# Two adaLN layers on eight cores: unread TensorE products from the start, first loads reordered, layer 0's modulation in two parts, the scale of q in the exponential

## The chip, the cores and the metric

One Trainium2 chip, eight cores, no communication between them. Each core takes one of four sequences and gives one half of its tokens; both cores of a sequence compute layer 0 for all 512 tokens. A run's time is that of its slowest core, in device microseconds; what is given for a kernel is the median of its runs. On each core TensorE (PE in the profile) multiplies matrices, VectorE (DVE), ScalarE (ACT) and GpSimd (POOL) work element by element, and SyncE (SP) issues the DMA loads.

## The reference, cut to what matters

Two layers, each an adaLN block: a modulation vector of six parts from a small input `c`, a layernorm scaled and shifted by two of the parts, an attention whose result is gated by a third, and the same again with a mixture of experts. The stretch in question is the start of layer 0:

```
mod = (silu(c) @ wmod).reshape(B, 6, 1, 128)
sa, ca, ga, sb, cb, gb = six parts of mod
ga = (2 * (ga >= 0) - 1) * max(|ga|, 0.25)         # gb likewise
h = layernorm(x) * (1 + ca) + sa
q = (h @ Wq) * 8 ** -0.25 ; k = (h @ Wk) * 8 ** -0.25     # 16 heads of 8
attn = softmax(causal(q @ k.T))
x = x + ga * ((attn @ (h @ Wv)) @ Wo)
```

For one core x is 128 features by 512 tokens, c one column of 128, wmod 128 by 768. The two factors on q and k make one factor of 8 ** -0.5 on the scores, called SCALE in the code.

## The kernel before, in words

The program is a row of blocks; in a block each engine runs its own list of instructions in order, they wait for each other on semaphores, and all engines leave a block together. The order of the work is written out by hand; there is no planner. The first block is layer 0's first layernorm (`add_layernorm`, name ln0a), the second its causal attention (`add_causal_attention`). Behind them come the experts, a second layernorm pair and layer 1.

**Loads.** SyncE issues all first loads from `load_first` (L1790 to L1800), one behind the other on one queue: c, the identity, x transposed (xT), all of wmod, the remaining constants, all query and key weights (wqk), wv, wo, layer 1's c and wmod, flags. The weights of the experts follow in the attention block.

**Layernorm block.** TensorE turns x's four tiles of 128 tokens (L193) as soon as xT is there. VectorE takes statistics of each tile (L236, L239), ScalarE the square root (L215), VectorE the reciprocal and the normalised tiles (L242, L245), in two halves of two tiles. TensorE turns the tiles back (L201). ScalarE writes h, scaled and shifted by two columns of the modulation (L224). Between the two sets of turns, TensorE's hook `middle` runs `Modulation.multiply` (L90): it waits for all of wmod and makes six products, each with a one-column right side; in float32 a product is two records in the trace. `Modulation.finish` on VectorE (from L96) then copies the six columns, adds 1 to the gains and bounds the gates, seven small operations. ScalarE starts with Silu of c (L84), loads the table for Sqrt and uses it once (L212), then waits for the statistics; after the square roots it rounds three constants to bf16 (L1877) and loads the table for Exp (L218). GpSimd sets buffers, then waits for all attention weights and multiplies the query weights by SCALE (L1886).

**Attention block.** `before` on TensorE waits for the attention weights, projects queries and keys of head groups 0 and 1 (L452, L457, 128x512 each) and makes the scores of group 0 (L480, with the mask in L484), three unread products behind each. ScalarE rounds each projection (L601, L606), VectorE stacks it (L653, L661), then takes the scores' maxima (L672). Periods 0 to 4 follow: in period p TensorE makes the key scores of group p in 12 steps (L506), and beside them the scores of group p + 1, projections of group p + 2 and the values of group p - 1. ScalarE takes the exponentials (L614), which carry no factor, since the queries have it already. Bank 7 of PSUM holds the turned maxima, and later the projections of group 2.

**Unread products.** `keep_clock` (L67) makes products of a buffer of zeros whose result nobody reads, 128x256 in bf16. `idle_products` of a layernorm says how many stand ahead of the first turns, ahead of the second turns, and behind each half of those; ln0a has none before.

## Time and profile before

| | |
|---|---|
| time, median of 3 runs | 278.37 us (277.85 to 281.79) |
| the profiled execution | 279.33 us; span of its slowest core, core 1, 277.5 us (others 275.2 to 276.5) |
| TensorE busy | 249.2 us, 90% of the span |
| VectorE, ScalarE, GpSimd busy | 174.9, 145.6, 131.0 us |
| loads | 13.02 MB, mean 47 GB/s |

Times below are microseconds from the span's start on the core named, unless they are marked ns. A row of the timeline gives start, duration, engine, line, operation, the tile written and the tiles read, shapes and how many were merged; the bracket gives how long the engine was idle just before and what ended that. An engine name with q is an instruction of its sequencer, such as the issue of a load.

### The profile page before, as it was taken

To read this page: it belongs to the slowest core of one execution; us is meant where nothing else is said; L and a number is where in the kernel's file an instruction comes from. 1 tells how busy PE (TensorE), PEld (TensorE's weight loads), DVE (VectorE), ACT (ScalarE), POOL (GpSimd) and SP (SyncE) were. 2 spreads that over 40 slices of the span, in tenths; PEclk is the share of its full clock that TensorE was granted. 3 is DMA by queue.
4 is the path that set the end of the run, shared out by engine and by line. 5 is a ranking of instruction groups with operands and counts; after the bars stand their busy time and mean duration, and the time that the engine had idled before them with its cause. 6 is when DMAs were issued, how large, how long until landed. Compare 5 with 4: busy or idle time off the path is not lost. (4 is left out here: it accounts for less than half of the span.)

```text
span 277.5 us, 4835 instructions; the slowest of 8 cores (275.2 to 277.5 us)
## 1 busy us (share of the span) xinstructions
PE 249.2 (90%) x1671; PEld 188.9 (68%) x1671; DVE 174.9 (63%) x421; ACT 145.6 (52%) x272; POOL 131.0 (47%) x192
## 2 busy tenths in 40 slices
PE   1599788899999869999978999999999999799996
PEld 1435654556556548888855677789989885599894
DVE  0528564675521689999985696878768562571663
ACT  4530363445483455545634856765646556578900
POOL 9523979768951059960062278548866400000000
PEclk9999999999999999999999999999999999999999
DMA  6575041402200043200010800000000000000000
GB/s 118 162 187 167 6 148 41 150 4 78 78 7 2 0 151 93 81 0 1 2 38 30 293 1 0 1 2 0 2 2 2 0 2 0 2 0 2 1 0 19
DMA packets 6055, 13.02 MB, mean 47 GB/s; under 512 B 1808, under 2 KB 3472, under 8 KB 5904
## 3 DMA queue, kind: packets, MB, share of 16 engines
q1 hardware_dynamic: 6032, 12.72, 15.5%
q8 instruction: 13, 0.21, 0.3%
q14 instruction: 10, 0.08, 0.1%
HBM read 12.59 MB, written 0.13 MB: 46 GB/s over the span
## 5 line engine op out<-in xcount | busy, mean ns | idle before, releaser
L614 ACT ACTIVATE cau_pT<-ps 128x512 f32<-128x512 f32 (+1 forms) x48 | 24.4, 528 | 29.7 <-PE ps L508 29.3
L672 DVE TENSOR_REDUCE cau_negmax<-ps 128x2 f32<-128x256 f32 (+3 forms) x32 | 25.6, 821 | 12.0 <-PE ps L484 11.8
L1186 DVE CUSTOM_DVE_ANT_0 ps<-ps,rel_diag 128x512 f32<-128x512 f32 x32 | 22.3, 700 | 15.4 <-PE ps L900 14.0
L1090 ACT ACTIVATE rel_probs<-ps,rel_negmax 128x512 f32<-128x512 f32 x32 | 21.9, 689 | 11.7 <-DVE rel_negmax L1186 11.2
L1865 POOL TENSOR_TENSOR up_lo<-raw,up_hi 128x512 fp32r<-128x512 f32 (+1 forms) x18 | 24.1, 1340 | 1.4
L1095 ACT COPY rel_pT<-ps 128x512 f32<-128x512 f32 x31 | 18.1, 583 | 11.8 <-PE ps L981 11.8
L1480 PE MATMUL ps<-h_hi,up_hi 128*128 128x512 f32 (+1 forms) x68 | 23.6, 346 | 0.0
L1482 PE MATMUL ps<-h_hi,up_lo 128*128 128x512 f32 (+1 forms) x68 | 23.0, 338 | 0.0
L1481 PE MATMUL ps<-h_lo,up_hi 128*128 128x512 f32 (+1 forms) x68 | 23.0, 338 | 0.0
L67 PE MATMUL ps<-idle 128*128 128x256 bf16 x130 | 18.5, 273 | 1.6 <-DVE ln_modulated L342 1.2
L981 PE MATMUL ps<-const,rel_probs 128*128 128x128 f32 x128 | 19.2, 274 | 0.1
L1555 ACT CAST m_hid_hi<-m_hidden 128x512 fp32r<-128x512 f32 x17 | 10.6, 621 | 13.6 <-DVE m_hidden L1598 11.1
L1652 PE MATMUL ps<-m_hidden,down 128*128 128x256 f32 x64 | 16.7, 383 | 0.6 <-DVE m_hidden L1715 0.6
L946 PE MATMUL ps<-pe,rel_g 128*128 128x132 f32 x128 | 17.2, 276 | 0.0
L981 PEld LDWEIGHTS ps<-const,rel_probs 128*128 128x128 f32 x128 | 14.6, 140 | 2.1 <-issue 0.5
L946 PEld LDWEIGHTS ps<-pe,rel_g 128*128 128x128 f32 x128 | 15.6, 190 | 0.2
L67 PEld LDWEIGHTS ps<-idle 128*128 128x128 bf16 x130 | 12.2, 99 | 4.8 <-DVE ln_modulated L342 1.8
L1715 DVE TENSOR_TENSOR m_hidden<-ps,m_acts 128x512 f32<-128x512 f32 x16 | 11.0, 692 | 6.9 <-PE ps L1669 5.6
L1856 POOL CAST up_hi<-raw 128x512 fp32r<-128x512 f32 (+1 forms) x18 | 11.9, 659 | 5.2 <-DMA raw<-in_up 3.6
L1340 POOL MEMSET r_stack<- 128x512 f32 (+1 forms) x2 | 0.8, 418 | 28.3 <-POOLq L167 28.3
L1578 DVE TENSOR_TENSOR m_hid_lo<-m_hidden,m_hid_hi 128x512 fp32r<-128x512 f32 x17 | 13.4, 790 | 1.1
L1480 PEld LDWEIGHTS ps<-h_hi,up_hi 128*128 128x128 f32 x68 | 12.8, 189 | 1.3
(303 smaller groups left out, 675.9 us busy)
## 6 DMA issues: line engine op xcount, KB each, us to landing
raw<-in_up SPq DMA_DIRECT2D x8, 512.0 KB, 4.2
down<-in_down SPq DMA_DIRECT2D x1, 2176.0 KB, 9.5
wqk<-in_wqk SPq DMA_DIRECT2D x2, 512.0 KB, 6.1
raw<-in_down SPq DMA_DIRECT2D x2, 512.0 KB, 3.6
wmod<-in_wmod SPq DMA_DIRECT2D x2, 384.0 KB, 7.3
const_own<-in_own SPq DMA_DIRECT2D x1, 522.0 KB, 5.3
raw<-in_pe SPq DMA_DIRECT2D x1, 512.0 KB, 3.2
raw<-in_wp SPq DMA_DIRECT2D x1, 512.0 KB, 4.0
```

Of the source, the lines that this page charges most:

```text
L67: pe.matmul(bank[:, 0:TQ], k["idle"][:, 0:P], k["idle"], start=True, stop=True, skip_group_check=True)
L614: act.activation(pT[:, (g * HG + h) % NPT, kind * T:kind * T + w], exp_bank(n)[:, 0:w], ACT.Exp).then_inc(exp_ready, 1)
L672: ve.tensor_reduce(negmax[:, i, col:col + QW + 1:QW], ps[:, first:first + 2, 0:(i + 1) * P], AX_X, ALU.max, negate=True).then_inc(max_read ...
L946: mm = pe.matmul(DIAG[:, i, m * REG:(m + 1) * REG], g32[n % 3][:, lo:lo + P], pe_32[:, m, keys], start=True, stop=True, skip_group_check=True)
L981: tr = pe.transpose(bank[:, jj * TQ + i * P:jj * TQ + (i + 1) * P], probs[:, n % 2, i, j * P:(j + 1) * P], k["ident"])
L1090: act.activation(probs[:, n % 2, i, :], S(i), ACT.Exp, bias=negmax[:, n, i:i + 1], scale=-1.0).then_inc(exp_ready, 1)
L1095: act.copy(pT[:, n % NPT, 2 * half:2 * half + 2, :].rearrange("p j q -> p (j q)"), TURN).then_inc(copied, 1)
L1186: ve.tensor_tensor_reduce(S(i), S(i), diag_of(n, i), -1.0, -NEG, ALU.add, ALU.min, negmax[:, n, i:i + 1]).then_inc(max_ready, 1)
L1480: pe.matmul(out, w_hi, h_hi, start=True, stop=False, skip_group_check=True)
L1481: pe.matmul(out, w_hi, h_lo, start=False, stop=False, skip_group_check=True)
L1482: return pe.matmul(out, w_lo, h_hi, start=False, stop=True, skip_group_check=True)
L1865: pool.tensor_tensor(parts[n][1][:, to], src, rounded.bitcast(F32), ALU.subtract).then_inc(raw_split, 1)
```

## The change

It does seven things. TensorE begins with 22 unread products, and makes 10 more behind the first turns, 4 behind the two modulation products, and 4 and 8 behind the second turns' halves. The first loads come in another order, wmod and wqk each in two parts: identity, xT, c, the first two sixths of wmod, group 0 of wqk, constants, the rest of wqk, wv, wo, the rest of wmod, then as before. Only shift and gain (`multiply_scales`, `finish_scales`) are made in the layernorm block, VectorE's part of it between its two halves of normalised tiles; the other four products (`multiply(pe, 2)`) and VectorE's arithmetic for them (`finish_rest`) come in the attention's period 0, and the projection of group 2 waits for them. The first projections wait for group 0's weights alone, the next two for the rest. ScalarE rounds the constants at the start of the attention block, and loads the table for Exp there, after the fourth rounding. GpSimd no longer scales the query weights; the exponential gets SCALE as its factor. Two buffers now share memory with others (`gate_diag` with the gated output weights, `early` with xP), and wmod stays until the attention ends.

```
...
+    def multiply_scales(self, pe, scales_loaded):
+        pe.wait_ge(scales_loaded, 16)
+        pe.wait_ge(self.silu_ready, 1)
+        for j in range(2):
+            mm = pe.matmul(self.psum[:, j:j + 1], self.wmod[:, j * D:(j + 1) * D], self.sil[:], start=True, stop=True, skip_group_check=True)
+        mm.then_inc(self.scales_made, 1)
+
+    def finish_scales(self, ve):
+        ve.wait_ge(self.scales_made, 1)
+        ve.tensor_copy(self.mod[:, 0:1], self.psum[:, 0:1]).then_inc(self.scales_ready, 1)
+        ve.tensor_scalar(self.mod[:, 1:2], self.psum[:, 1:2], 1.0, None, ALU.add).then_inc(self.scales_ready, 1)
+
+    def finish_rest(self, ve):
+        mod, sign, size, step = self.mod, self.sign, self.size, self.step
+        ve.wait_ge(self.made, 1)
+        ve.tensor_copy(mod[:, 2:6], self.psum[:, 2:6]).then_inc(step, 1)
...
-    def multiply(self, pe):
+    def multiply(self, pe, first=0):
...
-        for j in range(6):
+        for j in range(first, 6):
...
@@ add_layernorm, VectorE @@
             for c in range(2):
+                if c == 1:
+                    begin("vector_between", ve)
                 std_ready.wait(ve, c + 1)
...
@@ add_causal_attention @@
                 if g >= 2:
                     pe.wait_ge(qmax_ready, g - 1)
                     pe.wait_ge(k_stacked, g)
+                    pe.wait_ge(start["modulation"].ready, 1)
...
             def before():
-                pe.wait_ge(start["loaded"], start["loaded_count"])
+                pe.wait_ge(start["first_loaded"], 16)
                 project_queries(0)
                 project_keys(0)
+                pe.wait_ge(start["loaded"], 48)
                 project_queries(1)
                 project_keys(1)
+                pe.wait_ge(start["rounded"], 2)
...
                         key_scores(p, u)
+                    if p == 0 and u == 0:
+                        start["modulation"].multiply(pe, 2)
...
-                act.activation(pT[...], exp_bank(n)[:, 0:w], ACT.Exp).then_inc(exp_ready, 1)
+                act.activation(pT[...], exp_bank(n)[:, 0:w], ACT.Exp, scale=SCALE).then_inc(exp_ready, 1)
...
             def before():
+                start["round"](act)
                 for g in range(2):
                     round_queries(g)
                     round_keys(g)
+                load_table(act, k, ACT.Exp)
...
             def before():
+                ve.wait_ge(start["constants"], 16)
                 stack_queries(0)
...
+                    if p == 0 and s == 1:
+                        start["modulation"].finish_rest(ve)
...
@@ load_first @@
-            sp.dma_start(cvec[0][:], a["c0"]).then_inc(c_loaded, 16)
             sp.dma_start(k["ident"], a["const"][:, com["ident"]]).then_inc(x_loaded, 16)
             sp.dma_start(xT[:], a["xT"]).then_inc(x_loaded, 16)
-            sp.dma_start(wmod0[:], a["wmod0"]).then_inc(mod_loaded[0], 16)
+            sp.dma_start(cvec[0][:], a["c0"]).then_inc(c_loaded, 16)
+            sp.dma_start(wmod0[:, 0:2 * D], a["wmod0"][:, 0:2 * D]).then_inc(scales_loaded, 16)
+            sp.dma_start(wqk[0][:, :, 0], wqk0[:, :, 0]).then_inc(first_loaded, 16)
             sp.dma_start(const[:, P:], a["const"][:, P:]).then_inc(const_loaded, 16)
-            sp.dma_start(wqk[0][:], a["wqk0"].rearrange("p (m g n) -> p m g n", m=2, g=NG)).then_inc(attn_loaded[0], 16)
+            sp.dma_start(wqk[0][:, :, 1:NG], wqk0[:, :, 1:NG]).then_inc(attn_loaded[0], 16)
             sp.dma_start(wv[0][:], a["wv0"]).then_inc(attn_loaded[0], 16)
             sp.dma_start(wo[0][:], a["wo0"]).then_inc(attn_loaded[0], 16)
+            sp.dma_start(wmod0[:, 2 * D:], a["wmod0"][:, 2 * D:]).then_inc(mod_loaded[0], 16)
...
-            pool.wait_ge(attn_loaded[0], 48)
-            pool.tensor_scalar(wqk[0][:, 0], wqk[0][:, 0], SCALE, None, ALU.mult)
...
+                def begin_tensor(pe):
+                    pe.wait_ge(fixed_ready, 2)
+                    keep_clock(pe, k, ps[:, 6, :], 22)
...
+                def scales(pe):
+                    keep_clock(pe, k, ps[:, 6, :], 10)
+                    mod0.multiply_scales(pe, scales_loaded)
...
+                              scales_ready=mod0.scales_ready, idle_products=(0, 4, 4, 8),
...
```

## Rows read from the trace of the kernel before

**Rows 1.** Spans and mean granted TensorE clock of cores 0 and 1.

```profile
core 0: 276.5 us, clock 1.000
core 1: 277.5 us, clock 1.000
```

**Rows 2.** Timeline of core 1, the slowest, 0 to 16 us, all engines.

```profile
0.95 0.06 DVE L1870 MEMSET eps<- 128x1 f32 x1
...
1.64 0.42 SPq L1792 DMA_DIRECT2D xT<-in_xT  x1
2.11 0.43 SPq L1793 DMA_DIRECT2D wmod<-in_wmod  x1
...
2.88 0.20 ACT L84 ACTIVATE mod_silu<-c 128x1 f32<-128x1 f32 x1 [0.86 <-DMA c<-in_c]
...
3.11 1.28 ACT L212 ACT_TABLE_LOAD   x1
...
4.40 0.20 ACT L212 ACTIVATE ln0a_idle<-eps 128x1 f32<-128x1 f32 x1
...
6.14 1.12 PE L193 MATMUL ps<-const,xT 128*128 128x128 f32 x4 [6.14 <-DMA xT<-in_xT]
...
7.42 0.29 ACT L215 ACTIVATE ln0a_std<-ln0a_moments,eps 128x2 f32<-128x2 f32 x1 [2.81 <-DVE ln0a_moments L239]
...
8.90 0.73 DVE L245 TENSOR_SCALAR ln0a_norm<-ps,ln0a_moments,ln0a_rstd 128x128 f32<-128x128 f32 x2
...
9.33 2.72 PE L90 MATMUL ps<-mod_silu,wmod 128*128 128x1 f32 x12 [2.08 <-DMA wmod<-in_wmod]
...
10.19 0.70 ACT L1877 CAST const_bf<-const 128x128 bf16<-128x128 f32 x3 [1.88 <-DMA const<-in_const]
...
11.92 1.51 POOL L1886 TENSOR_SCALAR wqk<-wqk 128x512 f32<-128x512 f32 x1 [2.39 <-DMA wo<-in_wo]
...
13.12 1.02 ACT L224 ACTIVATE h<-ps,mod 128x256 f32<-128x256 f32 x2 [0.74 <-DVE mod L105]
...
14.44 2.04 PE L452 MATMUL ps<-h,wqk 128*128 128x512 f32 x2 [1.43 <-PEq L167]
```

**Rows 3.** Timeline of core 1, 14 to 42 us: the first scores.

```profile
20.59 0.38 PE L480 MATMUL ps<-cau_kst,cau_qst 32*128 32x256 f32 x2
```

**Rows 4.** Timeline of core 7, TensorE, 5 to 21 us.

```profile
13.07 2.04 PE L452 MATMUL ps<-h,wqk 128*128 128x512 f32 x2 [1.76 <-PEq L167]
...
16.61 1.11 PE L452 MATMUL ps<-h,wqk 128*128 128x512 f32 x2
...
18.51 0.38 PE L480 MATMUL ps<-cau_kst,cau_qst 32*128 32x256 f32 x2
```

**Rows 5.** Timeline of core 0, TensorE, 5 to 21 us.

```profile
5.51 1.11 PE L193 MATMUL ps<-const,xT 128*128 128x128 f32 x4 [5.51 <-DMA xT<-in_xT]
...
13.09 2.05 PE L452 MATMUL ps<-h,wqk 128*128 128x512 f32 x2 [1.76 <-PEq L167]
...
19.18 0.38 PE L480 MATMUL ps<-cau_kst,cau_qst 32*128 32x256 f32 x2
```

**Rows 6.** Timeline of core 1, TensorE, 142 to 145 us: unread products later.

```profile
142.44 1.47 PE L67 MATMUL ps<-idle 128*128 128x256 bf16 x12
144.53 0.72 PE L67 MATMUL ps<-idle 128*128 128x256 bf16 x5 [0.61 <-DVE ln_modulated L342]
```

**Rows 7.** DMA issue at 4.70 us, core 1: KB, us from issue to landing.

```profile
c<-in_c SPq DMA_DIRECT2D x1, 0.5 KB, 6.7
```

**Rows 8.** Instruction groups, ScalarE, 20 to 90 us: busy us, mean ns | idle before.

```profile
L614 ACT ACTIVATE cau_pT<-ps 128x512 f32<-128x512 f32 x32 | 18.8, 599 | 26.5 <-PE ps L508 26.2
...
L606 ACT ACTIVATE cau_khi<-ps,const 128x512 fp32r<-128x512 f32 x3 | 2.1, 688 | 3.8 <-PE ps L457 3.8
```

**Rows 9.** Timeline of core 1, 14 to 42 us: period 0.

```profile
33.08 0.48 PE L506 MATMUL ps<-cau_qmax,up_hi 128*128 128x384 f32 x2 [0.42 <-ACT cau_pT L614]
...
34.26 0.96 DVE L672 TENSOR_REDUCE cau_negmax<-ps 128x2 f32<-128x768 f32 x1 [2.32 <-PE ps L484]
```

More of the change, by code:

```diff
@@ L80, in __init__ @@
         self.silu_ready, self.made, self.step, self.ready = (nc.alloc_semaphore(f"{name}_{n}") for n in ("silu_ready", "made", "step", "ready"))
+        self.scales_made, self.scales_copied, self.scales_ready = (nc.alloc_semaphore(f"{name}_{n}") for n in ("smade", "scopied", "sready"))
     def silu(self, act):
@@ L84, in silu @@
         act.activation(self.sil[:], self.c, ACT.Silu).then_inc(self.silu_ready, 1)
-    def multiply(self, pe):
+    def multiply_scales(self, pe, scales_loaded):
[12 more added lines that the diff above has]
+        ve.tensor_copy(mod[:, 2:6], self.psum[:, 2:6]).then_inc(step, 1)
+        ve.wait_ge(step, 1)
+        gates, gain = mod[:, 2::3], mod[:, 4:5]
+        ve.tensor_scalar(sign[:], gates, 0.0, 2.0, ALU.is_ge, ALU.mult).then_inc(step, 1)
+        ve.tensor_scalar(size[:], gates, -1.0, None, ALU.mult).then_inc(step, 1)
+        ve.tensor_scalar(gain, gain, 1.0, None, ALU.add).then_inc(step, 1)
+        ve.wait_ge(step, 4)
+        ve.scalar_tensor_tensor(out=size[:], in0=size[:], scalar=0.25, in1=gates, op0=ALU.max, op1=ALU.max).then_inc(step, 1)
+        ve.wait_ge(step, 5)
+        ve.scalar_tensor_tensor(out=gates, in0=sign[:], scalar=-1.0, in1=size[:], op0=ALU.add, op1=ALU.mult).then_inc(self.ready, 1)
+    def multiply(self, pe, first=0):
         pe.wait_ge(self.loaded, self.all_loaded)
         pe.wait_ge(self.silu_ready, 1)
-        for j in range(6):
+        for j in range(first, 6):
             mm = pe.matmul(self.psum[:, j:j + 1], self.wmod[:, j * D:(j + 1) * D], self.sil[:], start=True, stop=True, skip_group_check=True)
@@ L219, in _ @@
             if scales_ready is not None:
-                act.wait_ge(scales_ready, 1)
+                act.wait_ge(scales_ready, 2)
             if not by_vector:
@@ L613, in exp @@
                 w = WIDTHS[kind]
-                act.activation(pT[:, (g * HG + h) % NPT, kind * T:kind * T + w], exp_bank(n)[:, 0:w], ACT.Exp).then_inc(exp_ready, 1)
+                act.activation(pT[:, (g * HG + h) % NPT, kind * T:kind * T + w], exp_bank(n)[:, 0:w], ACT.Exp, scale=SCALE).then_inc(exp_ready, 1)
             def copy_out(g):
@@ L1297, in __init__ @@
         self.xT, self.xP, self.k = xT, xP, k
-        self.early = ctx.enter_context(nc.sbuf_tensor("sel_early", [P, T], F32))
         self.reversed = ctx.enter_context(nc.sbuf_tensor("sel_rev", [P, TQ], F32))
@@ L1302, in select @@
     def select(self, ve):
-        ve.tensor_scalar(self.early[:], self.xT[:], self.k["early"], None, ALU.mult).then_inc(self.scaled, 1)
+        ve.tensor_scalar(self.xP[:], self.xT[:], self.k["early"], None, ALU.mult).then_inc(self.scaled, 1)
         ve.wait_ge(self.scaled, 1)
@@ L1306, in select @@
             tokens = slice(half * TQ, (half + 1) * TQ)
-            ve.scalar_tensor_tensor(out=self.xP[:, tokens], in0=src, scalar=self.k["late"], in1=self.early[:, tokens],
+            ve.scalar_tensor_tensor(out=self.xP[:, tokens], in0=src, scalar=self.k["late"], in1=self.xP[:, tokens],
                                     op0=ALU.mult, op1=ALU.add).then_inc(self.ready, 1)
@@ L1902, in build_program @@
             output0 = Output(nc, layer0, "cau", wo[0][:], T, 2)
+            wmod0 = layer0.enter_context(nc.sbuf_tensor("wmod0", [P, 6 * D], F32))
+            mod0 = Modulation(nc, layer0, "mod0", cvec[0][:], wmod0, mods[0], mod_loaded[0], ps[:, 7, :], (c_loaded, 16))
             with nc.sbuf_tensor("h0", [P, T], F32) as h0:
-                with nc.sbuf_tensor("wmod0", [P, 6 * D], F32) as wmod0, ExitStack() as inner:
-                    mod0 = Modulation(nc, inner, "mod0", cvec[0][:], wmod0, mods[0], mod_loaded[0], ps[:, 7, :], (c_loaded, 16))
-                    def begin_scalar(act):
-                        mod0.silu(act)
-                        act.wait_ge(fixed_ready, 2)
-                    def wait_tile(pe, t):
-                        if t == 0:
-                            pe.wait_ge(x_loaded, 32)
-                    add_layernorm(nc, "ln0a", ln_sems, banks_of(ps, T), xT[:], h0[:], T, mod(0, 1), mod(0, 0), k, tile_ready=wait_tile,
-                                  scales_ready=mod0.ready, next_act=ACT.Exp,
-                                  first={"sync": lambda sp: load_first(sp, wmod0), "scalar": begin_scalar, "vector": prepare_constants, "gpsimd": prepare_attention},
-                                  middle={"tensor": mod0.multiply, "vector": mod0.finish, "scalar": round_constants})
@@ new lines, in begin_scalar, with wait_tile @@
+                def begin_scalar(act):
+                    mod0.silu(act)
+                    act.wait_ge(fixed_ready, 2)
+                def begin_tensor(pe):
+                    pe.wait_ge(fixed_ready, 2)
+                    keep_clock(pe, k, ps[:, 6, :], 22)
+                def wait_tile(pe, t):
+                    if t == 0:
+                        pe.wait_ge(x_loaded, 32)
+                def scales(pe):
+                    keep_clock(pe, k, ps[:, 6, :], 10)
+                    mod0.multiply_scales(pe, scales_loaded)
@@ new lines, in build_program @@
+                add_layernorm(nc, "ln0a", ln_sems, banks_of(ps, T), xT[:], h0[:], T, mod(0, 1), mod(0, 0), k, tile_ready=wait_tile,
+                              scales_ready=mod0.scales_ready, idle_products=(0, 4, 4, 8),
+                              first={"sync": lambda sp: load_first(sp, wmod0), "tensor": begin_tensor, "scalar": begin_scalar, "vector": prepare_constants,
+                                     "vector_between": mod0.finish_scales, "gpsimd": prepare_attention},
+                              middle={"tensor": scales})
@@ L1919, in build_program @@
                 banks, handover = add_causal_attention(nc, ps, xT, xP, h0, vall, wqk[0], wv[0][:], output0, mod(0, 2), k, keys, selection, raw_split,
-                                                       {"sync": load_background, "loaded": attn_loaded[0], "loaded_count": 48, "flags": (late_loaded, 16 * 11)},
+                                                       {"sync": load_background, "loaded": attn_loaded[0], "first_loaded": first_loaded, "flags": (late_loaded, 16 * 11), "constants": const_loaded,
+                                                        "round": round_constants, "rounded": rounded, "modulation": mod0},
```

7 lines of the change are left out of this document (4 added, 3 removed).

## The prediction, written before the changed kernel was run

> **What bounds the kernel now.** I read the cores first, then the timeline of the opening microseconds, then the same stretch on other cores. The slowest core spans 277.5 us with a mean granted clock of 1.000 [rows 1]. A clock at full all along is not what the opening's records show, so the rates below are taken from durations. The order there, on the slowest core [rows 2]: xT lands and the transposes start at 6.14; VectorE ends the last normalisation at 9.63 (8.90 + 0.73); TensorE could turn the tokens back then, but it has begun the six modulation products at 9.33, when wmod landed, and they hold it for 2.72 us. VectorE's seven small operations on them take from 12.05 to 13.1, ScalarE writes h from 13.12 to 14.14, and the first projection starts 0.30 later, at 14.44. Four projections then run until the first scores at 20.59 [rows 3]. So TensorE idles or runs at half rate on the path for 20 us.
>
> That the projections run at half rate is seen on core 7 [rows 4]: the first pair takes 13.07 to 16.61, 3.54 us, the second pair, of the same shapes, 16.61 to 18.51, 1.90 us. Of the two levels, 1.2 and 2.4 GHz, the first pair shows the lower. TensorE had worked nearly without a gap for 3.5 us there; on cores 0 and 1 nearly all four stay slow: 6.09 and 6.15 us [rows 2, 3, 5].
>
> What comes after the first scores is the same length on each core: 276.5 - 19.18 = 257.3 us on core 0, 277.5 - 20.59 = 256.9 on core 1 [rows 1, 3, 5]. A core that starts 1.4 us later ends about that much later, so time taken out of the opening stays out.
>
> **Which time the sum starts from.** The profiled execution took 279.33 us with core 1 as its slowest, whose wmod was late: TensorE waited for it until 9.33. The median run, 278.37, is 0.96 below, and core 0 spans 1.0 less than core 1. I take core 0 for the median run and core 1 as the control.
>
> **The change, step by step, on core 0.**
>
> *xT one place earlier.* c's issue goes from ahead of it to behind it; an issue takes 0.47 (1.64 to 2.11 [rows 2]). xT lands at 5.51 - 0.47 = 5.04 [rows 5].
>
> *22 unread products.* They wait for eps's memset (0.95 + 0.06 [rows 2]) and so start near 1.05. At full rate 12 take 1.47 and 5 take 0.72 [rows 6], 0.107 each, so 22 are 2.4 us at full rate, 4.7 at half: TensorE is free between 3.4 and 5.8, and the transposes, queued behind, start between 5.04 and 5.8. How early the clock rises under them no row shows. After the start of steady work it rose 3.5 us later on core 7, some 5 later on core 1; from 1.05 that is 4.5 to 6.3, so I take transposes at 5.6, half rate till about 6.3 and full rate from there. This step costs 0.1 against 5.51.
>
> *c behind xT.* Silu now waits for c at xT's landing, since a 0.5 KB load issued behind the large ones took 6.7 us [rows 7], where the first one, with nothing ahead, had landed at 2.88 [rows 2]. Queued behind it on ScalarE: Silu 0.20, the Sqrt table 1.28, the dummy Sqrt 0.20, with gaps 1.72 us, and the first std, which is wanted 1.28 after the transposes start (6.14 to 7.42 [rows 2]). Core 0: c at 5.15, free at 6.9, wanted at 6.9: nothing. Core 1: c at 5.8, free at 7.5, transposes at 5.75, wanted at 7.05: 0.45 late. Bounds: c two issues later than now, 3.8, no cost (no gain either, since the transposes wait for xT); at 6.7 after an issue at 1.64, 8.3, and 3.1 late. I take ring order, just behind xT.
>
> *Ten products, two scales, VectorE's two operations.* After the transposes come 10 products and 4 records of two products: at half rate 1.12 + 2.1 + 4/12 of 2.72, to 9.7; with the clock up at 6.3, to about 8.1. VectorE reaches the scales 0.9 before the second pair of normalisations ends, at 8.2. Their weights, 128 KB behind 320 KB, land by about a third of what wmod took after xT: 5.04 + 1.1 at most. So no wait; 0.3 for the two operations (seven take 1.07, 12.05 to 13.12 [rows 2]). From transposes to the last normalisation is 3.49 us now (6.14 to 9.63) and 3.8 after: 9.4.
>
> *Out of the path:* four modulation products, the wait for all of wmod, the gate arithmetic, and POOL's scaling of wqk with its wait for wo (11.92 to 13.43 [rows 2]). What is late next: the last turn back (a quarter of 1.12 [rows 2] and its way out, 0.35) to 9.75, then the 8 unread products, 0.86, to 10.6; ScalarE's second half of h ends at 10.3. TensorE ends last; with the 0.30 of handover the projections start at 10.9 against 13.09: **-2.2**. SP has two more issues, 0.47 each, and is done before 8; POOL had idled 2.39 before 11.92 [rows 2], so it is done by 9.53.
>
> *Projections at full rate:* twice 1.90, 3.8 us, against 6.09: **-2.3**. What is waited for inside: the first wqk part (448 KB ahead of it, where wmod with 704 KB in all had landed by 9.33); the rest of wqk, wv and wo, which with more ahead of them had landed by 11.92 [rows 2] and are wanted at 12.8. The three casts of constants move ahead of the first rounding, which waits for the first projection, 0.95. They take 0.70 [rows 2], so they are hidden. The Exp table goes to the idle stretch before the first exponentials, part of ScalarE's 26.5 us of idling there [rows 8].
>
> *Four modulation products in period 0.* Twelve records take 2.72 us at half rate [rows 2], so eight at full rate are 0.91, set between two key scores, of which the second next idles 0.42 for ScalarE now [rows 9]. Bounds 0 and 0.91 (added work in the same queue can't shorten it); the idle covers 0.42, and of the 0.49 left I take **+0.3**, since TensorE waits for others again before the period ends. VectorE's seven operations take about 1.07 [rows 2] where it now idles 2.32 [rows 9]; queued behind them are the maxima, and project_queries(2), three key scores on, waits for them.
>
> *Scale in the exponential.* No exponential here has a factor. Identity with a factor and a bias column takes 688 ns, Exp with neither 599 [rows 8]; but Sqrt with a bias column takes 0.29 and Silu without one 0.20 [rows 2], so the column alone explains the 0.09. I take 0; at 0.09 for each it would cost little, as ScalarE idles 26.5 us before 32 of them [rows 8].
>
> Sum: -2.2 - 2.3 + 0.3 = -4.2, so 278.37 - 4.2 = **274.2 us**. Control on core 1: projections start at 5.75 + 0.45 + 3.8 + 0.35 + 0.86 + 0.3 = 11.5 against 14.44, then 3.8 against 6.15, +0.3: -5.0, and 279.33 - 5.0 = 274.3.
>
> **Rivals.**
>
> *The clock does not rise before attention* (0.08). The products read zeros and nothing here shows their like raising the clock from idle; for it, the half-rate stretch after the busy 9.33 to 13.0 on core 1. Then scales are made at 9.9, normalised 11.1, turned back 11.7, 8 products to 13.4, projections 13.7 to 19.8, +0.3: 20.1 against 19.18, **279.3, slower than before**. It decides whether the clock is still low when the scales' products run and stays low at the first projection.
>
> *It rises late,* between 8 and 12 (0.13): the opening is nearly that, the projections fast: scores at 12.6 + 3.8 + 0.3, 16.7: 275.9.
>
> *A small load is late* (0.10): the scales as late as wmod on core 1, 9.33 after an issue at 2.11 [rows 2], make VectorE wait till 9.9 instead of 8.2: 275.9. With c 3.1 late: 277.3.
>
> *Given back later* (0.05): half the gain lost to a wait in a later stage, 276.3; against it the equal remainders above.
>
> *The switch of table holds ScalarE longer than its load* (0.02): as much again as the load, 1.28, would make std that late on every core, 275.5. Against it, 0.02 us lie between that load's end and the next activation [rows 2]. The Trainium skill, "ScalarE: Activation LUTs", section "What ACT_TABLE_LOAD costs", gives 2.66 us for every switch to another set, a drain of 1.38 included, which speaks against Silu in this place; by it the total would be 275.6.
>
> **How the numbers follow.** The forecast has 0.47: 273.1 (transposes at 5.04, the unread tail hidden, modulation free: 1.1 less) to 275.2 (modulation at 0.91, transposes at 5.8). Runs before differ by 0.5, so the low end is 272.6; the high end takes in the late rise, the late load and half a gain, 277.3. About 2% is what a measurement here can tell from no change: 272.8 and 283.9. Faster by that needs all the best ends together and a saving beside them: 0.12; slower by it 0.03; within, 0.85.
>
> **What would show it.** Right: first projection near 11 on most cores, pairs of projections at 1.9 us, first scores near 14.7, the rest 257 us. Wrong: transposes behind half-rate products beyond 5.8; Silu's end past 7 with std waiting on it; VectorE waiting for the scales; the casts ending after the keys are stacked; project_queries(2) waiting for the gates. If half-rate pairs remain after 11, the clock step failed.

## The result: the opening gained what was forecast, the slowest core kept 1.7 us of it

The changed kernel takes **276.7 us** (median of 20 runs, 275.3 to 279.0). The ratio to the kernel before is **0.9938, 95% interval [0.9916, 0.9960]**: 1.7 us less, where 4.2 were forecast. The plain medians differ by 1.8 to 2.9: the kernel before has 278.5 us in the 96 executions that are counted below, and 279.6 in the 20 that go with the 20 of the changed kernel, for which no spans of single cores are on record. The time lies inside the range of the prediction; the effect, by the ratio, is under half of the forecast. (Executions in which cores of a die run at a far lower clock throughout, 289 us and more, are left out of every comparison here.)

The opening of core 0 in the changed kernel, TensorE's timeline: start us, duration us, engine, line, operation and tiles.

```profile
1.08 4.77 PE L67 MATMUL ps<-idle 128*128 128x256 bf16 x22 [1.08 <-DVE eps L1912]
5.69 0.60 PE L220 MATMUL ps<-const,xT 128*128 128x128 f32 x4
...
10.79 1.10 PE L482 MATMUL ps<-h,wqk 128*128 128x512 f32 x2 [0.30 <-PEq L194]
...
13.44 1.02 PE L487 MATMUL ps<-h,wqk 128*128 128x512 f32 x2
14.40 0.38 PE L510 MATMUL ps<-cau_kst,cau_qst 32*128 32x256 f32 x2
```

The 22 products take 4.77 us, the half rate (3.9 to 4.9 us over the eight cores, so on some the rate rises within them). The transposes behind them take 0.60 where they took 1.11 [rows 5]: from there the records show the full rate, the first projection comes at 10.79 instead of 13.09, the four projections take 3.61 us instead of 6.09, and the first scores come at 14.40 instead of 19.18. That is 4.8 us on this core; over the eight cores the first scores come 4.5 earlier on average, at 14.9 instead of 19.4. The end of core 0's span keeps 3.7 of its 4.8 (276.45 to 272.74). Core 6, now the slowest, keeps nothing of 3.3: it ended at 275.2 before and ends at 275.9 now:

Spans and mean granted TensorE clock by core, changed kernel.

```profile
core 0: 272.7 us, clock 0.998
...
core 4: 273.8 us, clock 0.993
...
core 6: 275.9 us, clock 0.994
core 7: 272.1 us, clock 1.000
```

The metric is the slowest core. Core 6 is 3.8 us longer than core 7, and its mean clock is lower. TensorE's timeline of core 6, the first scores and the first product behind the router:

```profile
15.70 0.38 PE L510 MATMUL ps<-cau_kst,cau_qst 32*128 32x256 f32 x2
...
97.71 0.66 PE L1398 MATMUL ps<-const,r_stack 128*128 128x128 f32 x4 [2.40 <-DVE r_stack L1481]
```

and of core 7:

```profile
13.88 0.39 PE L510 MATMUL ps<-cau_kst,cau_qst 32*128 32x256 f32 x2
...
95.43 0.66 PE L1398 MATMUL ps<-const,r_stack 128*128 128x128 f32 x4 [1.91 <-DVE r_stack L1481]
```

So 1.8 of the 3.8 stand already at the first scores, and 2.3 when the router is done (0.5 of that in the wait for it). The last 1.5 come behind the router: to the first turns of layer 1 core 6 takes 42.1 us, core 7 40.6. Core 6's stretches from 94 us (busy us and instructions of TensorE, weight loads, VectorE, ScalarE, GpSimd; then TensorE's granted clock, DMA share, GB/s) show this last part:

```profile
94.00:96.00 2.00, 1.31 (x6) 0.74 (x4) 1.77 (x16) 1.64 (x3) 0.93 (x2) 1.00 0.79 315
96.00:98.00 2.00, 0.29 (x3) 0.29 (x4) 1.97 (x3) 0.00 (x0) 1.86 (x3) 1.00 0.00 0
98.00:100.00 2.00, 2.00 (x9) 1.62 (x8) 1.64 (x3) 1.65 (x4) 1.78 (x3) 0.64 0.06 10
100.00:102.00 2.00, 2.00 (x6) 1.58 (x5) 1.49 (x4) 0.64 (x3) 1.94 (x2) 0.51 0.79 252
```

This is the start of layer 0's experts. TensorE has next to nothing to do from 96 to 98 (0.29 us busy, it waits for the router), and in the two stretches behind that, with work all the time, its granted clock is 0.64 and 0.51: the lower level, 1.2 GHz, for part and then nearly all of it.

Over many runs, a core's execution has a mean granted clock of 0.996 or more, or one of 0.995 or less, as the profiled cores with one such stretch have; I call the second kind *low-clock*. In 96 executions of the kernel before, 89 of 768 cores are low-clock (12%), and such a core is the slowest of its execution 43 times in 96. In 20 executions of the changed kernel it is 46 of 160 (29%), and the slowest core is one of them **19 times in 20**. The other cores have a median span of 275.5 us before and 272.8 after, 2.7 less; the slowest of them in an execution is 3.1 less on average (276.4 and 273.3). Above that one the slowest core of all stands 1.9 us on average, where it was 0.6 before. So low-clock cores take back about 1.4 of the 3.1, which leaves the 1.7 of the ratio.

### The profile page after: what moved, and what is told of

It reads as the page before. It is cut to its first block and busy times, and to the rows that moved or that the text cites. A ratio compares the mean times of both kernels' runs of the same rounds, so it can differ in the third digit from the quotient of the medians.

```text
span 275.9 us, 4935 instructions; the slowest of 8 cores (272.1 to 275.9 us)
## 1 busy us (share of the span) xinstructions
PE 255.3 (93%) x1719; PEld 193.5 (70%) x1719; DVE 174.3 (63%) x423; ACT 146.0 (53%) x272; POOL 129.3 (47%) x191
## 5 line engine op out<-in xcount | busy, mean ns | idle before, releaser
L67 PE MATMUL ps<-idle 128*128 128x256 bf16 x178 | 26.8, 291 | 2.6 <-DVE ln_modulated L371 1.2
L1518 PE MATMUL ps<-h_hi,up_hi 128*128 128x512 f32 (+1 forms) x68 | 24.4, 358 | 0.0
L1134 ACT COPY rel_pT<-ps 128x512 f32<-128x512 f32 x31 | 18.1, 583 | 11.9 <-PE ps L1020 11.9
L1520 PE MATMUL ps<-h_hi,up_lo 128*128 128x512 f32 (+1 forms) x68 | 23.7, 348 | 0.0
L1519 PE MATMUL ps<-h_lo,up_hi 128*128 128x512 f32 (+1 forms) x68 | 23.7, 348 | 0.0
L67 PEld LDWEIGHTS ps<-idle 128*128 128x128 bf16 x178 | 18.0, 106 | 7.4 <-DVE ln_modulated L371 1.8
L1020 PE MATMUL ps<-const,rel_probs 128*128 128x128 f32 x128 | 19.2, 274 | 0.1
L1604 ACT ACTIVATE m_acts<-ps 128x512 f32<-128x512 f32 x18 | 10.7, 598 | 13.8 <-PE ps L1520 13.7
L1518 PEld LDWEIGHTS ps<-h_hi,up_hi 128*128 128x128 f32 x68 | 13.2, 194 | 1.7
L1519 PEld LDWEIGHTS ps<-h_lo,up_hi 128*128 128x128 f32 x68 | 13.2, 194 | 1.7
L1520 PEld LDWEIGHTS ps<-h_hi,up_lo 128*128 128x128 f32 x68 | 13.1, 192 | 1.7
L1631 DVE TENSOR_TENSOR m_scaled<-ps,m_acts 128x512 f32<-128x512 f32 x16 | 11.0, 691 | 5.1 <-PE ps L1520 4.9
```

What stands on the lines that cost most here:

```text
L67: pe.matmul(bank[:, 0:TQ], k["idle"][:, 0:P], k["idle"], start=True, stop=True, skip_group_check=True)
L1020: tr = pe.transpose(bank[:, jj * TQ + i * P:jj * TQ + (i + 1) * P], probs[:, n % 2, i, j * P:(j + 1) * P], k["ident"])
L1518: pe.matmul(out, w_hi, h_hi, start=True, stop=False, skip_group_check=True)
L1519: pe.matmul(out, w_hi, h_lo, start=False, stop=False, skip_group_check=True)
L1520: return pe.matmul(out, w_lo, h_hi, start=False, stop=True, skip_group_check=True)
```

## The experiments

Four theories came up. **T1:** the fall behind the wait for the router sets the slowest core. **T2, the rival:** the falls cost both kernels the same, and something else ate the gain. **T3,** from the traces of two cores side by side: GpSimd makes that wait long. **T4:** c's load, moved behind xT, is late on half of the cores. The list of all runs comes first; c→ACT means that ScalarE's own queue loads c, "hold" that GpSimd waits for the router, "products" the unread products of the opening. Time is the median, core span the median of the cores that are not low-clock.

| kernel | time, us | ratio to before [95%] | core span, us | low-clock cores |
|---|---|---|---|---|
| before | 278.5 | 1.000 [0.997, 1.003] | 275.5 | 89 of 768 |
| changed | 276.7 | 0.994 [0.992, 0.996] | 272.8 | 46 of 160 |
| e2 changed, products in the wait | 276.9 | 0.993 [0.991, 0.996] | 273.1 | 7 of 96 |
| e3 before, products in the wait | 278.9 | 1.002 [1.000, 1.005] | 275.6 | 6 of 96 |
| e4 changed, c first | 275.3 | 0.989 [0.984, 0.994] | 272.0 | 8 of 48 |
| e5 changed, hold | 277.1 | 0.994 [0.991, 0.998] | 272.3 | 15 of 88 |
| e6 before, hold | 278.3 | 0.997 [0.995, 1.000] | 275.2 | 8 of 96 |
| e7 changed, c→ACT | 276.0 | 0.988 [0.984, 0.992] | 271.6 | 13 of 48 |
| **e8 changed, c→ACT, hold** | **273.7** | **0.980 [0.977, 0.984]** | 271.6 | **0 of 48** |
| e9 = e8 without the products | 276.2 | 0.990 [0.986, 0.994] | 273.2 | 5 of 40 |
| e10 = before, products, hold | 275.9 | 0.989 [0.986, 0.991] | 272.8 | 10 of 88 |
| **e11 = e8, memset split** | **273.4** | **0.980 [0.977, 0.983]** | 271.1 | **0 of 48** |
| e12 = e8, longer wait | 275.9 | 0.991 [0.988, 0.994] | 272.9 | 26 of 48 |
| e13 changed, no products | 279.4 | 1.004 [1.002, 1.006] | 275.6 | 13 of 96 |
| e14 before, products | 275.7 | 0.991 [0.988, 0.995] | 272.8 | 3 of 40 |

### The wait for the router, covered by unread products

```
                 if u == NSH - 1:
+                    keep_clock(pe, k, C(0), 16)
                     router.turn(pe)
```

> The kernel before, unchanged, for the span and the granted clock of every core over many runs. Theory 1 (the changed kernel's slowest core is one whose TensorE falls to half rate beside the wait for the router in layer 0's experts, and the kernel before pays less for it): cores with a mean granted clock of 0.995 or less occur here too, but are at most 1 us longer than the others (profiled execution: core 6 at 0.994 had the shortest span, 275.2), so the slowest core of a run is usually one at 0.998 to 1.000, and the time stays at 277.8 to 278.4. Theory 2 (the falls cost both kernels the same, and something else ate the gain): here too the slowest core carries a low clock in most runs and stands 2 to 3 us above the others.

> The changed kernel with 16 unread products (2.0 us at full rate, going by 0.122 us each) on TensorE ahead of its wait for the router's stacked weights in layer 0's experts, where it stood idle for 1.9 to 2.4 us. Theory 1: the fall to half rate behind that wait goes, no core is above 273.5 us of span, the time is 275.0 us, about 1.7 us below the changed kernel's 276.7 and 1.2% below the kernel before. Theory 2 (the falls cost both the same and are not tied to this wait): falls stay, the time stays at 276.7 within 0.4.

> The kernel before with the same 16 unread products in the same place. Theory 1: it has little to gain, since its falls lay ahead of the wait: 278.0 us within 0.4, no change against the kernel before. Theory 2: it gains what the changed kernel gains from them, about 1.5 us.

The kernel before against itself stays at 1.000. T1 expected its low-clock cores to be at most 1 us longer than the others and seldom the slowest. They are 1.8 us longer (medians 277.0 and 275.2 in these runs; 276.8 and 275.5 over the 96 executions) and the slowest in 7 of 12 executions, so on that point T1 was wrong. A fall costs the same in both kernels: from the router to the first turns of layer 1, core 3 of e1 takes 41.2 us with a fall, where the other cores with a long wait there take 39.7 to 39.9; it is the 42.1 against 40.6 above. What differs is how many cores fall.

Covering the wait takes the low-clock cores from 29% to 7%, as T1 has it and T2 has not, so the wait and the falls are connected. But the time stays at 276.9, where T1 expected 275.0: the 16 products last 1.9 us, longer than the wait on cores where it is only 0.85, and those cores get longer (273.1). On the kernel before the cover gains nothing either, so e3 does not tell the two apart.

### Why the wait is long on some cores only

The same microseconds on two cores of the changed kernel, timeline of all engines. Core 0:

```profile
93.78 0.61 POOL L1898 CAST up_hi<-raw 128x512 fp32r<-128x512 f32 x1 [3.25 <-DMA raw<-in_up]
...
94.47 1.30 POOL L1907 TENSOR_TENSOR up_lo<-raw,up_hi 128x512 fp32r<-128x512 f32 x1
94.69 1.13 DVE L1481 TENSOR_TENSOR r_stack<-r_comb,r_stack 128x32 fp32r<-128x32 f32 x1
...
95.88 0.55 PE L1398 MATMUL ps<-const,r_stack 128*128 128x128 f32 x3 [1.83 <-DVE r_stack L1481]
```

Core 1:

```profile
95.78 0.19 DVE L1481 TENSOR_TENSOR r_stack<-r_comb,r_stack 128x32 fp32r<-128x32 f32 x1
...
96.03 0.66 PE L1398 MATMUL ps<-const,r_stack 128*128 128x128 f32 x4 [0.85 <-DVE r_stack L1481]
...
96.59 0.61 POOL L1898 CAST up_hi<-raw 128x512 fp32r<-128x512 f32 x1 [4.89 <-DMA raw<-in_up]
```

VectorE's last router step, 128x32, takes 0.19 us on core 1 and 1.13 us on core 0. There GpSimd's subtraction of the next layer's weights started 0.22 ahead of it and ended at 95.77, and the step ends at 95.82. What differs is when the raw weights landed and GpSimd began: 3.7 us after the router's first product on core 0, 5.4 on core 1, where the router is done by then. This is the rule of the Trainium skill, "SBUF — State Buffer", section "Who interferes with whom": a VectorE operation with two SBUF inputs and a GpSimd operation that reads SBUF exclude one another, and whichever began first keeps the other out to its end. The trace agrees: 95.77 and 95.82.

So TensorE's wait is 0.85 us on some cores and 1.8 to 2.4 on others (core 6: 2.40), and core 0 loses 1.0 us that core 1 does not, fall or no fall. In the kernel before such a core made up part of it: behind the router, cores with a long wait took 39.7 to 39.9 us to layer 1 and cores with a short one 40.3 to 40.7, where the changed kernel takes 40.6 with either (cores without a fall; two profiled executions before, one after). This gives T3, and beside it T4 was tested:

The hold (e5, e6, e8):

```
             router.zero(pool)
+            pool.wait_ge(router.stacked, 2)
             start["gpsimd"](pool)
```

c at the head of the queue (e4), and c on ScalarE's queue (e7, e8); in both the load's line behind xT goes:

```
+            sp.dma_start(cvec[0][:], a["c0"]).then_inc(c_loaded, 16)
             sp.dma_start(k["ident"], a["const"][:, com["ident"]]).then_inc(x_loaded, 16)
...
                 def begin_scalar(act):
+                    act.dma_start(cvec[0][:], a["c0"]).then_inc(c_loaded, 16)
                     mod0.silu(act)
```

> The changed kernel with the load of c0 back at the head of the queue, ahead of the identity and xT (the order of before for these three). Theory that c's late landing costs cores 1, 3, 5 and 6 1.2 us (normalised there at 10.2 to 10.6 against 8.7 to 9.4 on the others): all cores then have the last normalisation at 8.7 to 9.5 and the first scores at 13.9 to 14.8, but xT lands one issue later, 0.45 us. Slowest core 0.5 to 0.8 us shorter on average, time 276.0 to 276.3. Rival (the landing order has no part in the slowest core's time, since the fall decides it): 276.7 to 277.0.

> The changed kernel with GpSimd's splitting of the next weights in layer 0's experts held until the router's two stacked weights are written. Theory 3 (the 1.13 us that the last router step on VectorE takes on five of eight cores, instead of 0.19, is GpSimd's weight splitting beside it; it lengthens TensorE's wait from 0.85 to between 1.8 and 2.4 us, and only a wait of that length is followed by the fall to half rate): the last step takes 0.19 us on all cores, from the router's logits to its turn it is 4.8 us on all (4.8 or 5.8 to 6.4 before), layer 0's experts take 43.7 us on all cores, hardly any core (under 8%, against 46 of 160 in the changed kernel) shows a granted clock of 0.995 or less, and the time is 274.9 us, set by the cores where c lands late. Rival (the step waits for something else, or the falls do not hang on the wait's length): the step stays 1.13 us somewhere, falls stay at about 29% of cores, 276.7 us.

> The kernel before with the same hold of GpSimd. Theory 3: the same 1.0 us goes on about five of eight cores, and the falls (33 of 312 cores) with it; since the slowest core there is mostly one where the clock rises late, the time falls by 0.3 to 1.0 us, to 277.4 to 278.1. Rival (the hold is worth the same in both): 1.8 us less.

> The changed kernel with c0 loaded by ScalarE's own queue, so that it neither stands behind xT nor ahead of it. Theory that c behind xT costs up to 1.2 us on half of the cores: the last normalisation ends at 8.7 to 9.3 on all cores and the first scores come at 13.9 to 14.6, with xT landing as in the changed kernel (5.0 to 5.8); time 275.2 to 275.6, as with c first (275.3) or 0.2 below it. Rival (what c first gained came from something else, such as fewer falls by luck): 276.5 or more.

> Both together: c0 on ScalarE's queue and GpSimd held until the router is done. If the two losses are apart and add up: all cores between 271.2 and 272.2 us of span, no falls, time 273.7 us, 1.7% below the kernel before, which is the forecast's 274.2 and a little more. If they overlap (the wait for the router took up what c cost): 274.7 us, no better than either alone.

T4 first. ScalarE's timeline of core 6 in the changed kernel, and VectorE's beside it:

```profile
6.70 0.20 ACT L85 ACTIVATE mod_silu<-c 128x1 f32<-128x1 f32 x1 [4.68 <-DMA c<-in_c]
...
6.92 1.28 ACT L239 ACT_TABLE_LOAD   x1
...
8.21 0.20 ACT L239 ACTIVATE ln0a_idle<-eps 128x1 f32<-128x1 f32 x1
8.32 0.46 ACT L242 ACTIVATE ln0a_std<-ln0a_moments,eps 128x2 f32<-128x2 f32 x2
8.63 0.17 DVE L271 RECIPROCAL ln0a_rstd<-ln0a_std 128x2 f32<-128x2 f32 x1 [1.10 <-ACT ln0a_std L242]
```

xT had been transposed from 5.75 on, but c lands only at 6.70, and the table chain behind it holds std: VectorE waits 1.10 us for it. Over the cores Silu starts at 4.2 to 6.8 in this execution, at 4.3 to 8.4 in e5's, at 2.7 to 2.9 with c first (e4) and at 3.1 to 4.1 on ScalarE's queue (e7). The last normalisation ends at 8.9 to 9.5 and 8.5 to 9.3 there, at 8.7 to 10.6 in the changed kernel and at up to 12.2 in e5. In the opening both edits do what was expected of them, and the cores get 0.8 and 1.2 us shorter. The times, 275.3 and 276.0, lie below the 276.0 to 276.3 expected of e4 and above the 275.2 to 275.6 expected of e7 (ratios 0.989 and 0.988): low-clock cores remain in both, 17 and 27%.

T3. In e5 the step takes 0.19 on all eight cores and the router's products to its turn 4.8 us (5.0 on one), as expected; the time did not follow, 277.1 us where 274.9 was expected. In the profiled execution c is late by up to 3 us, and 15 of 88 cores are still low-clock. With the same short wait e6, e9 and e10 have 8 to 13% of them too; the profiled ones of e5, e6 and e9 fall ahead of the wait, at 95.4, 97.0 and 95.2 us, the one of e10 in the opening, at 8.0. What brings those stays open. On the kernel before the hold is worth 0.3%, and its low-clock cores mostly stay (8 of 96). With both edits, e8, nothing is left of either; core 2 of it, all engines:

```profile
93.99 0.19 DVE L1481 TENSOR_TENSOR r_stack<-r_comb,r_stack 128x32 fp32r<-128x32 f32 x1
...
94.23 0.66 PE L1398 MATMUL ps<-const,r_stack 128*128 128x128 f32 x4 [0.85 <-DVE r_stack L1481]
94.24 0.61 POOL L1898 CAST up_hi<-raw 128x512 fp32r<-128x512 f32 x1 [4.35 <-DVE r_stack L1481]
```

GpSimd begins when the step is written, and the wait is 0.85 us. No low-clock core in 48, **273.7 us, 2.0% [1.6, 2.3] below the kernel before**: the time that was expected if the two losses add up.

### The wait alone, without GpSimd

```
+        if not self.grouped:
+            for j in range(3):
+                ve.memset(self.scratch[:, j], 0.0)
         ve.tensor_copy(stack[:, :, 0:E], comb[:]).then_inc(self.stacked, 1)
```

> The changed kernel with c0 on ScalarE's queue and GpSimd held (273.7 us, no core of 48 below 0.995 of the clock), and three memsets of 128x512 on VectorE ahead of the router's stacked weights, to a tile that nothing reads: TensorE's wait for the router is then about as long as GpSimd had made it (1.8 to 2.4 us instead of 0.85), with no GpSimd work beside it. Theory 3 (the length of TensorE's wait brings the fall, whatever makes it long): cores at 0.995 or less are back, 20 to 35% of them, each 2 to 3 us longer; undisturbed cores are longer by the memsets alone, 1.0 to 1.5 us; the time is 276.0 to 277.5 us. Rival (GpSimd's work beside the router brings the fall): no such cores, 274.7 to 275.2 us.

TensorE's timeline of core 2 in e12:

```profile
95.80 0.66 PE L1400 MATMUL ps<-const,r_stack 128*128 128x128 f32 x4 [2.41 <-DVE r_stack L1486]
96.21 0.49 PE L1523 MATMUL ps<-h_hi,up_hi 128*128 128x512 f32 x1
96.53 0.41 PE L1524 MATMUL ps<-h_lo,up_hi 128*128 128x512 f32 x1
96.77 0.60 PE L1525 MATMUL ps<-h_hi,up_lo 128*128 128x512 f32 x1
97.17 0.63 PE L1523 MATMUL ps<-h_hi,up_hi 128*128 128x512 f32 x1
...
99.73 0.62 PE L1525 MATMUL ps<-h_hi,up_lo 128*128 128x512 f32 x1
100.15 0.42 PE L1523 MATMUL ps<-h_hi,up_hi 128*128 128x512 f32 x1
```

GpSimd is held here too, and yet, behind an idle wait of 2.41 us, the products go from 0.41 to 0.63 us each, and back to 0.42 at 100.15. 26 of 48 cores are low-clock, against none of 96 in e8 and e11 with a wait of 0.85. So an idle wait of this length is enough to bring the fall, with no GpSimd work beside it. The other traces agree: over the profiled executions of all kernels, 14 of the 35 waits for the router of about 1.8 us and more are followed by a fall within 1.5 us, and none of the shorter ones is. (Of the other nine low-clock cores there, seven fall ahead of the wait and two in the opening.) More cores fell than either theory said (20 to 35%), each for less (0.8 us between the medians, not 2 to 3); the time, 275.9, came just below the 276.0 to 277.5 expected.

### Which part of the change is worth what

> The changed kernel with c0 on ScalarE's queue and GpSimd held (273.7 us), less every unread product of the opening (22 ahead of the transposes, 10 ahead of the scales, 4, 4 and 8 behind). Theory as in the forecast (they raise the clock and do nothing else): the first projection starts at 10.2 to 11.1 as before, but the clock rises only 15 to 19 us into the span, the projections take 5.5 to 6.1 us instead of 3.6, the first scores come at 16.3 to 17.0, and the time is 276.1 us. Rival (the clock rises early without them, from the transposes and the ten real products): 273.7 to 274.5.

> The kernel before with GpSimd held (278.3 us) and the unread products alone, in the same places, with its old order of loads, the modulation in one piece and q scaled by GpSimd. Theory A (the forecast's split: 2.3 us for projections at full rate, 2.2 us for the order of loads and the modulation in two parts): the first projection still starts at 13.1 on the median core, the first scores come at 16.8, 276.0 us. Theory B (the six modulation products on the old path run at full rate too, 1.4 us instead of 2.72): the first projection starts at 11.8, the first scores at 15.4, 274.7 us, and the other parts of the change are worth only about 1 us.

> The changed kernel without its unread products in the opening, GpSimd and c0 as the change has them. If the products (an early clock rise) are what makes the long wait for the router be followed by a fall more often: cores at 0.995 or less are about 10%, as in the kernel before (33 of 312), the undisturbed cores stand at 274.5 us (1.7 us above 272.8, the products' worth in the earlier run), time 277.3 us. If the rest of the change raised the number: about 29% again (46 of 160), time 278.5 us or more.

> The kernel before with the unread products alone, GpSimd not held. If the products raise the number of falls: about 29% of cores at 0.995 or less, undisturbed cores at 272.8 to 273.5 us, time 277.0 us, hardly better than the changed kernel (276.7). If not: about 10%, time 275.5 to 276.0 us, as with GpSimd held (276.0), and this part alone would have done better than the whole change.

The edits take out or put in the five groups of unread products (22, 10, 4, 4, 8) and nothing else:

```
-                    keep_clock(pe, k, ps[:, 6, :], 22)
...
-                    keep_clock(pe, k, ps[:, 6, :], 10)
...
-                              scales_ready=mod0.scales_ready, idle_products=(0, 4, 4, 8),
+                              scales_ready=mod0.scales_ready,
```

In e14, the products alone make the kernel before 0.9% faster; in e13, all the rest of the change without them makes it **0.4% slower**, 279.4 us. (Expected were 277.3 with about 10% of low-clock cores, or 278.5 and more with 29%; it is 13.5% of them, as in the first case, with a time as in the second.) Core 6 of e13 shows one part of why (timeline of ScalarE, VectorE and TensorE):

```profile
7.90 0.20 ACT L85 ACTIVATE mod_silu<-c 128x1 f32<-128x1 f32 x1 [5.88 <-DMA c<-in_c]
...
9.84 0.17 DVE L271 RECIPROCAL ln0a_rstd<-ln0a_std 128x2 f32<-128x2 f32 x1 [3.92 <-ACT ln0a_std L242]
...
13.16 2.04 PE L482 MATMUL ps<-h,wqk 128*128 128x512 f32 x2 [0.90 <-PEq L194]
```

c lands at 7.90, VectorE waits 3.92 us for std, and the first projection comes at 13.16, no earlier than before (12.7 to 14.4), at half rate. The four cores with a late c have their first scores at 18.1 to 19.2, the other four at 17.0 to 17.5. The other part lies behind the opening. Over the eight cores the first scores still come 1.2 us earlier than in the two profiled executions of the kernel before (18.0 against 19.2 on average), but what follows takes 1.2 longer (258.0 against 256.8): 0.3 for the modulation, 0.5 in layer 0's experts, 0.4 in the last stage. With c moved and GpSimd held it is the other way round: e8 against e10 (both with products and hold, 273.7 and 275.9) makes these parts, with c's new place, worth 2.2 us, and e8 against e9 makes the products worth 2.5. In e10 the time came as theory A had it; the modulation's products do run at full rate there, as B said (1.40 us for twelve records on core 0 of e14 against 2.72 [rows 2]), but the first projection still comes at 12.3 to 13.6 there.

Low-clock cores are 3 of 40 with the products alone (e14), 13 of 96 with the rest (e13) and 46 of 160 with both. The kernel before has the long wait as often as the changed one (10 of 16 profiled cores against 5 of 8) and fewer falls. The counts of e14 and e13 do not settle which part brings them: no profiled core of e14 has a long wait (0.89 to 1.23 us; its one low-clock core falls in the opening, at 10.6), and both low-clock cores of e13's profile fall ahead of the wait. Taken by what follows a long wait, the traces point at the products: with them (changed kernel, e4, e7, e12) 13 of 21 long waits are followed by a fall, without them (kernel before and e1, e13) 1 of 14. With the products the wait also ends some 3 to 4 us earlier in the span; which of these matters is **not settled**.

### The last stage

From the first down product of layer 1's experts to the end takes 31.4 us before and 31.7 to 31.9 in the changed kernel and in all its variants so far but e12.

> The changed kernel with c0 on ScalarE's queue and GpSimd held, and the one memset of the ones on VectorE split into 16 (15 more instructions, 8 columns each, beside the wait for xT). For the 0.36 us that the last stage is longer in every kernel with the change (31.73 against 31.38 from the first down product to the end): if it is a stop of VectorE tied to the place of an instruction in its stream (before the fifth product of hidden units on every core), the stop moves ahead by several of them or out of the stage; the last stage is then 31.38 again, time 273.4, or the stop is seen at another product. Rival (it is a wait for another engine at that product): the stop stays at the fifth product, 31.73.

```
-            ve.memset(ones[:], 1.0)
+            for j in range(0, P, 8):
+                ve.memset(ones[:, j:j + 8], 1.0)
```

VectorE's timeline of that stage on core 0, changed kernel:

```profile
254.43 0.69 DVE L1753 TENSOR_TENSOR m_hidden<-ps,m_acts 128x512 f32<-128x512 f32 x1 [0.41 <-PE ps L1707]
255.89 1.44 DVE L1753 TENSOR_TENSOR m_hidden<-ps,m_acts 128x512 f32<-128x512 f32 x2 [0.77 <-ACT m_acts L1732]
```

and in e11:

```profile
253.67 0.69 DVE L1754 TENSOR_TENSOR m_hidden<-ps,m_acts 128x512 f32<-128x512 f32 x1 [0.41 <-PE ps L1708]
254.78 0.69 DVE L1754 TENSOR_TENSOR m_hidden<-ps,m_acts 128x512 f32<-128x512 f32 x1 [0.42 <-PE ps L1708]
```

In the changed kernel one multiplication of VectorE starts 0.36 late (0.77 idle, 0.41 at the others), at the same place on all eight cores. With 15 more instructions far ahead in its stream the stop is gone: the stage takes 31.4 us on six cores, 31.6 on two, and the time is 273.4 us, the lowest of all kernels here (the interval of its ratio overlaps that of e8; the gain is read from the stage). The stop is gone in e12 too, on all eight cores, with three more instructions on VectorE and the stage at 31.4 to 31.6 us. The work at that product is the same in all of them, so the stop goes with what stands ahead in VectorE's stream; that the instruction's place there is the cause fits this and is not shown further. What the engine does in that time no row shows.

## Why the prediction was right or wrong

- **xT earlier, the 22 products, the clock.** Right: transposes forecast at 5.6, on core 0 at 5.69; products at half rate 4.7, 4.77; full rate from then on, where 6.3 was forecast. On cores 3 and 6 the transposes still take 1.06 and 0.93 us, on the others 0.60 to 0.66. In this kernel the rivals that the clock stays low or rises late are out, though the products read zeros. The rate can be lost again: on core 1 of e10's profiled execution, with the same products, the granted clock is at the lower level for 10.2 us from 8.0 on.
- **No wait for the scales, last normalisation at 9.4, projections at 10.9.** Right on cores 0, 2, 4 and 7: on core 0 it ends at 9.23, the first projection is at 10.79.
- **Projections 3.8 us:** 3.61. **Modulation in period 0, +0.3:** from the first key scores to the start of the last exponential 51.03 us before and 51.31 after on core 0. **Scale in the exponential, 0:** 599 ns [rows 8] and 599 after. Right, all three.
- **c behind xT: mis-sized.** The term put c right behind xT, in the order of the queue, for nothing on core 0 and 0.45 on core 1. It is 1.2 us on four of eight cores of the profiled execution and up to 3 in e5's; the end of 3.1 that the text held as a bound was real. It was weighed at 0.10, and as one late load. On core 6 the transposes of xT begin at 5.75, and c, issued right behind xT, lands at 6.70.
- **"Time taken out of the opening stays out": this step failed.** It rested on two cores of one execution [rows 1, 3, 5] that both have the long wait for the router (2.38 and 2.26 us idle), the same clock and the same stop-free last stage, so the comparison could not show what differs between cores. On core 0 of the changed kernel, 4.78 us out of the first scores become 3.71 at the end: 0.28 for the modulation, as forecast, 0.22 in layer 0's experts, 0.54 in the last stage, 0.03 elsewhere. On the two cores with the fall the experts take 46.2 and 46.8 us, from the first L1518 to the first turns of layer 1, where the other six take 43.7 to 44.8. The control, core 1, came down by 4.6 where 5.0 was forecast, but by a chance of its own: its wait for the router was 2.26 us before and is 0.85 now, and its experts take 43.7 us instead of 44.1.
- **The sum on the slowest core.** The rival *given back later* (0.05, 276.3) has the right sign and nearly the right time; it spoke of a wait in a later stage without saying which. That the time lies inside the range is owed to the high end, which took in such a loss, and not to the sum. The low-clock core of the kernel before was in the first view (clock 0.994 on core 6, with the shortest span of all), and as it cost nothing there it was not asked what it would cost with another start.
- **The table switch** was rightly rated low: 1.28 us, then the next activation 0.01 later (6.92, 8.21 on core 6). The 2.66 us of the Trainium skill, "ScalarE: Activation LUTs", section "What ACT_TABLE_LOAD costs", do not show in this trace.
- **With both losses taken away** (e8) the forecast's parts are there: products 2.5 where 2.3 were forecast, order and division (with c moved) 2.2 where 2.2 less 0.3 were, 273.7 us where 274.2 was. The last is close partly by luck, since the hold also takes something off the kernel before: against that one with the hold (e6, 278.3) the gain is 4.6 us, where 4.2 were forecast.

## What to carry to other kernels

The time of eight cores is that of the slowest, so a forecast has to ask what each core can still lose behind the change, not what one core keeps: list the idle waits of the bounding engine and what their length hangs on (here GpSimd beside a 0.19 us step of VectorE). Equal remainders on two cores prove little when both carry the same wait. And keep a small load that many wait for from standing behind a large one: with c at the head of the queue the time was 0.989 of before, with c on ScalarE's queue 0.988, where the change itself took 0.994.

## What the runs showed of the hardware that was not expected

- A 128x32 VectorE subtraction with both inputs in SBUF stood for 1.13 us instead of 0.19 behind a GpSimd operation that had begun 0.22 us earlier.
- After 2.41 us of idle TensorE, 26 of 48 cores fell to the lower level of the clock; after 0.85 us, none of 96 (e8 and e11). In e5, e6, e9 and e10, with the same short wait, 38 of 312 are low-clock, the profiled ones by a fall ahead of the wait or in the opening.
- 22 products on zeros, with results that nothing reads, were enough to bring the full rate for the first real work, at 5.0 to 5.7 us, on six of eight cores.
- A stop of 0.36 us of VectorE moved out of a stage when 15 instructions were added 250 us ahead of it (e11), or three some 160 us ahead (e12).
